# Six directional passes of 16 rows on 96 partitions become six of 12 rows on 128 partitions

## The edit

Chunks have 12 rows in place of 16, so six passes cover rows 0 to 71 on partitions 0 to 95. Partitions 96 to 127 hold the last 24 rows: pass ch works there on channels 32 * (ch // 2) to 32 * (ch // 2) + 31 and on rows 72 + 12 * (ch % 2) onward. Each pass still has 24 taps. The input comes from a padded copy of x, in two loads a pass, which replaces the zeroed edge rows; the normalisation is split into up to three pieces where the two lane groups have different edges. Per-channel weights are held in three layouts of 128 lanes. TensorE's first-image matmuls use 128x128 diagonal matrices that are loaded (1.4 MB) and not computed. The weighted sum of the extra lanes is copied by ScalarE to the partitions of its channels (accs), and its high part is made after the sixth pass. The constants of the interleaving are set anew.

```diff
-CR = 16
-NCH = H // CR
+CR = 12
+NCH = 6
+SPARE = 32
+LANES = C + SPARE
+SP0, NSPARE = NCH * CR, 2
+CHUNKS = NCH + NSPARE
+NST = H // CR
...
-XSTAT = CR * W // BANK
+XSTAT = 3
+XSTATS = NST * XSTAT
+SB = CR * W // XSTAT
...
-LEAD = 8
-EARLY_TAPS = 8
-UNIT_USES, UNIT_AT = 20, AT_ROWS + 8
+LEAD = 9
+EARLY_TAPS = 10
+UNIT_USES, UNIT_AT = 17, AT_ROWS + 5
 assert UNIT_AT + (LEAD - 2) * UNIT_USES <= AT_E
-SUMS_AFTER = (0, 0, 0, 1, 1, 1)
+SUMS_AFTER = (0, 0, 1, 1, 1, 1)
...
+        acc = nc.alloc_sbuf_tensor_at("acc", [LANES, CR, W], F32, offset=s0)
 
         x1 = sb("x1", [C + 1, N])
-        xin = sb("xin", [C, 2, XR, XP])
-        feat = sb("feat", [C, DIRS, CR * W])
+        xin = sb("xin", [LANES, 2, XR, XP])
+        feat = sb("feat", [LANES, DIRS, CR * W])
...
+        accs = nc.alloc_sbuf_tensor_at("accs", [C, NSPARE, CR, W], F32, offset=r0_)
+        diag = nc.alloc_sbuf_tensor_at("diag", [LANES, 3, KT, LANES], F32, offset=r0_)
+        assert NSPARE * CR * W * 4 <= 2 * RBYTES and 3 * KT * LANES * 4 <= 2 * RBYTES + ABYTES
...
-        feats_d = nc.dram_tensor("feats_d", (DIRS, C, N), F32, kind="Internal").ap()
+        feats_d = nc.dram_tensor("feats_d", (DIRS, NCH, LANES, CR * W), F32, kind="Internal").ap()
...
+        def third(ch):
+
+            return ch // 2
+
+        def spare(ch):
+
+            return SPARE * third(ch), SPARE * (third(ch) + 1)
...
+        def free_after(r0):
+
+            return min(NG, (r0 + CR) // GR + 1)
...
+                x, (c0, c1), r0 = image(a["xp"], b), spare(ch), SP0 + ch % 2 * CR
...
-                sp.dma_start(xin[:, q % 2, at:at + hi - lo, PAD:PAD + W],
-                             x[:, lo * W:hi * W].rearrange("c (r w) -> c r w", w=W)).then_inc(xin_loaded[q % 2], 16)
+                    sp.wait_ge(last_dir_sums, NCH)
+                into = xin[:, q % 2].rearrange("c r w -> c (r w)")
+                sp.dma_start(into[0:C], x[:, ch * CR * XP:(ch * CR + XR) * XP]).then_inc(xin_loaded[q % 2], 16)
+                sp.dma_start(into[C:LANES], x[c0:c1, r0 * XP:(r0 + XR) * XP]).then_inc(xin_loaded[q % 2], 16)
...
-                        sp.dma_start(feats_d[d, :, ch * CR * W:(ch + 1) * CR * W], feat[:, d]).then_inc(feat_stored[d], 16)
+                        sp.dma_start(feats_d[d, ch], feat[:, d]).then_inc(feat_stored[d], 16)
...
+            pool.wait_ge(x_stat, XSTATS // 2)
+            pool.dma_start(diag[:], a["diag"]).then_inc(diag_ready, 16)
...
             def norm_chunk(b, q):
+
                 ch = NCH - 1 - q
-                lo, hi = max(0, ch * CR - PAD), min(H, ch * CR + CR + PAD)
-                at = lo - (ch * CR - PAD)
                 if q == 0:
-                    act.wait_ge(gnx_small, b * GN_SMALL + GN_SMALL)
-                act.wait_ge(xin_loaded[q % 2], (b * (NCH // 2) + q // 2 + 1) * 16)
-                v = xin[:, q % 2, at:at + hi - lo, PAD:PAD + W]
-                act.activation(v, v, ACT.Identity, scale=xpar[:, 0:1], bias=xpar[:, 1:2]).then_inc(xin_ready, 1)
+                    act.wait_ge(gnx_small, b * GNX_SMALL + GNX_SMALL)
+                act.wait_ge(xin_loaded[q % 2], (b * (NCH // 2) + q // 2 + 1) * 32)
+                r0, r1 = PAD if ch == 0 else 0, XR - PAD if ch % 2 else XR
+                parts = [(0, LANES, r0, r1)]
+                if r0 > 0:
+                    parts.insert(0, (C, LANES, 0, r0))
+                if r1 < XR:
+                    parts.insert(0, (0, C, r1, XR))
+                for p0, p1, a0, a1 in parts:
+                    v, par = xin[p0:p1, q % 2, a0:a1, PAD:PAD + W], xpar[p0:p1, third(ch)]
+                    last = act.activation(v, v, ACT.Identity, scale=par[:, 0:1], bias=par[:, 1:2])
+                last.then_inc(xin_ready, 1)
...
-                    for half in range(2):
-                        act.wait_ge(last_dir_sums, 2 * q + half + 1)
-                        act.activation(feat[:, d].rearrange("p (s h n) -> p s h n", s=2, h=2)[:, half],
-                                       conv_ps[0:C, half, :, 0:TR * W], ACT.Identity).then_inc(last_dir_made, 1)
+                    act.wait_ge(last_dir_sums, q + 1)
+                    act.activation(feat[:, d].rearrange("p (h n) -> p h n", h=CR // TR), dir_ps[:, q % 2, :, 0:TR * W],
+                                   ACT.Identity).then_inc(last_dir_made, 1)
                     return
                 act.activation(feat[:, d].rearrange("p (r c) -> p r c", c=W),
                                xin[:, q % 2, PAD + dy:PAD + dy + CR, PAD + dx:PAD + dx + W],
-                               ACT.Identity, scale=first_w[d]).then_inc(tap_first, 1)
+                               ACT.Identity, scale=wt[:, third(ch), d * KT:d * KT + 1]).then_inc(tap_first, 1)
...
-                if beside[0] is not None and 0 <= n < LEAD - 2 and after % 4 == 0:
-                    unit_work(beside[0], n + 1, after // 4)
+                if beside[0] is not None and 0 <= n < LEAD - 2 and after % 3 == 0:
+                    unit_work(beside[0], n + 1, after // 3)
...
             def fg_high(b, ch):
+
+                c0, c1 = spare(ch)
                 act.wait_ge(combo, (b * NCH + ch + 1) * DIRS)
-                act.activation(rows(e_hi, ch * CR, CR), acc[:], ACT.Identity).then_inc(fg_hi, 1)
+                act.activation(rows(e_hi, ch * CR, CR), acc[0:C], ACT.Identity).then_inc(fg_hi, 1)
+                act.activation(accs[c0:c1, ch % 2], acc[C:LANES], ACT.Identity).then_inc(spare_moved, 1)
+
+            def fg_high_spare(b, t, second):
+
+                act.wait_ge(spare_moved, (b + 1) * NCH)
+                if second:
+                    act.wait_ge(fin_ready, (b - 1) * NG + free_after(SP0 + t * CR))
+                act.activation(rows(e_hi, SP0 + t * CR, CR), accs[:, t], ACT.Identity).then_inc(fg_hi, 1)
...
+            def group_norm_x(b):
+
+                st = group_norm(b, xstats, gnx_small, GNX_SMALL, gnx_ps, gnx_pow, 0, xpar[0:C], x_stat, (b + 1) * XSTATS)
+                for g in range(3):
+                    st(dve.tensor_copy(xpar[C:LANES, g, :], xpar[SPARE * g:SPARE * (g + 1), 0, :]))
...
-                    dve.scalar_tensor_tensor(out=dst, in0=src, scalar=taps_w[d](k), in1=dst,
+                    dve.scalar_tensor_tensor(out=dst, in0=src, scalar=wt[:, third(ch), d * KT + k:d * KT + k + 1], in1=dst,
...
-                st(dve.tensor_scalar(l0v[:, 8:12], l0v[:, 12:16], l0v[:, 18:19], None, ALU.mult))
+                st(dve.tensor_scalar(l0w[0:C], l0v[:, None, 12:16].broadcast_to([C, 3, DIRS]), l0v[:, 18:19], None, ALU.mult))
+                for g in range(3):
+                    st(dve.tensor_copy(l0w[C:LANES, g, :], l0w[SPARE * g:SPARE * (g + 1), 0, :]))
...
-                                dve.wait_ge(fg_ready, b * NCH + ch)
+                                dve.wait_ge(fg_ready, b * CHUNKS + ch)
+                                dve.wait_ge(spare_moved, b * NCH + ch)
                             if second:
-                                dve.wait_ge(fin_ready, (b - 1) * NG + min(NG, 2 * ch + 3))
+                                dve.wait_ge(fin_ready, (b - 1) * NG + free_after(ch * CR))
...
             def fg_low(b, ch):
-                dve.wait_ge(fg_hi, b * NCH + ch + 1)
-                dve.tensor_tensor(rows(e_lo, ch * CR, CR), acc[:], rows(e_hi, ch * CR, CR).bitcast(F32),
+                dve.wait_ge(fg_hi, b * CHUNKS + ch + 1)
+                whole = acc[0:C] if ch < NCH else accs[:, ch - NCH]
+                dve.tensor_tensor(rows(e_lo, ch * CR, CR), whole, rows(e_hi, ch * CR, CR).bitcast(F32),
                                   ALU.subtract).then_inc(fg_ready, 1)
...
+                group_norm_x(b)
                 between()
-                edge_rows(b, 0)
-                taps(b, 0, hooks=[(2, between), (6, between), (10, between)])
-                taps(b, 1, 0, EARLY_TAPS, hooks=[(2, between), (6, between)])
+                taps(b, 0, hooks=[(5, between), (11, between)])
+                taps(b, 1, 0, EARLY_TAPS, hooks=[(4, between), (9, between)])
...
-                    dve.wait_ge(tap_done, unit_taps(b, LEAD - 1, KT - 1, 0 if first_image(b) else 1))
-                    if first_image(b):
-                        dve.wait_ge(last_dir_sums, LEAD)
-                    edge_rows(b, NCH - 1)
...
-                        taps(b, u, hooks=[(n, split) for n in (1, 3, 5, 6, 8, 10, 12)])
+                        taps(b, u, hooks=[(n, split) for n in range(1, TAPS // 2 + 1)])
...
+                    for t in range(NSPARE):
+                        fg_low(b, NCH + t)
...
+                    for h in range(CR // TR):
+                        for k in range(KT):
+                            dy, dx = tap_shift(DIRS - 1, k)
+                            r0 = PAD + dy + h * TR
+                            last = pe.matmul(dir_ps[:, q % 2, h, 0:TR * W], diag[:, third(NCH - 1 - q), k, :],
+                                             xin[:, q % 2, r0:r0 + TR, PAD + dx:PAD + dx + W],
```

(65 more changed lines are left out.)

126 lines of the change are left out of this document (52 added, 74 removed).

## The program it belongs to

```python
x = x + _L0_conv_ref(_gn(x), L0_conv_w_h, L0_conv_w_v, L0_conv_w_d45, L0_conv_w_d135, L0_conv_w_att1, L0_conv_w_att2, L0_conv_w_proj)
x = x + _L1_conv_ref(_gn(x), L1_conv_temperature, L1_conv_w_qkv, L1_conv_w_proj, L1_conv_w_kv, L1_conv_w_q1, L1_conv_w_q2, L1_conv_w_kvconv, L1_conv_w_projf)
return x
```

```python
def _L0_conv_ref(x, w_h, w_v, w_d45, w_d135, w_att1, w_att2, w_proj):
    diag = jnp.eye(7, dtype=x.dtype)
    anti = jnp.fliplr(diag)
    feat_h = _dwconv(x, w_h, ((0, 0), (3, 3)))
    feat_v = _dwconv(x, w_v, ((3, 3), (0, 0)))
    feat_d45 = _dwconv(x, w_d45 * diag, ((3, 3), (3, 3)))
    feat_d135 = _dwconv(x, w_d135 * anti, ((3, 3), (3, 3)))
    feats = jnp.stack([feat_h, feat_v, feat_d45, feat_d135], axis=1)
    context = jnp.mean(feats * feats, axis=(3, 4)).reshape(x.shape[0], -1)
    hid = jax.nn.leaky_relu(context @ w_att1.T, negative_slope=0.2)
    attn = (hid @ w_att2.T).reshape(x.shape[0], 4, DIM)
    attn = jax.nn.softmax(attn, axis=1)[..., None, None]
    feat_geom = jnp.sum(attn * feats, axis=1)
    return lax.conv_general_dilated(feat_geom, w_proj, (1, 1), ((1, 1), (1, 1)), dimension_numbers=DN)

def _gn(v, G=32, eps=1e-05):
    B_, C_, H_, W_ = v.shape
    g = v.reshape(B_, G, C_ // G, H_, W_)
    m = jnp.mean(g, axis=(2, 3, 4), keepdims=True)
    s = jnp.var(g, axis=(2, 3, 4), keepdims=True)
    return ((g - m) / jnp.sqrt(s + eps)).reshape(v.shape)
```

## The kernel as it stood

| what | us |
|---|---|
| median of 3 runs | 3823.45 (3815.48 to 3824.29) |
| the profiled execution: its own time | 3822.84 |
| the profiled execution: span of the trace | 3821.3 |
| TensorE (PE) matmuls busy | 3564.4 (93%) |
| VectorE (DVE) busy | 3051.6 (80%) |
| ScalarE (ACT) busy | 1641.6 (43%) |

### Its profile

The page is one execution under the profiler, slowest core; times in us unless marked ns, Lnnn a source line. Parts: engine busy times, 40 slices in busy tenths (PEclk is TensorE's granted clock), DMA queues, the critical chain, the costliest instruction groups (busy, mean ns, idle before and its releaser), DMA issues.

```text
span 3821.3 us, 59038 instructions
## 1 busy us (share of the span) xinstructions
PE 3564.4 (93%) x22658; PEld 2966.5 (78%) x22658; DVE 3051.6 (80%) x2893; ACT 1641.6 (43%) x2728; POOL 210.6 (6%) x376
## 2 busy tenths in 40 slices
PE   4659999999999999999999999999999999999998
PEld 2348778878698687887789786987878877887877
DVE  7988989789888899789897898878997898962040
ACT  3421872148521674128721485215841187212630
POOL 1001000100001000010001000010000100000000
PEclk8879999999999999999999999999999999999999
DMA  5355222923147231652229231472316522171002
GB/s 117 99 135 135 68 67 36 225 75 80 36 101 187 70 76 38 156 134 68 67 35 226 75 80 36 101 179 70 84 38 147 142 68 66 33 178 38 1 8 31
DMA packets 164726, 344.28 MB, mean 90 GB/s; under 512 B 110336, under 2 KB 110576, under 8 KB 164432
## 3 DMA queue, kind: packets, MB, share of 16 engines
q1 hardware_dynamic: 141392, 255.36, 27.2%
q0 software_dynamic: 23040, 84.95, 10.1%
HBM read 189.27 MB, written 150.99 MB: 89 GB/s over the span
## 4 chain that ended last, share of the span: by engine, by line
PE 41%; DVE 28%; issue 19%; DMA 8%; ACT 2%; SPq 0%; DVEq 0%; POOL 0%; ACTq 0%; POOLq 0%
DVE feat L715 18%; PE banks L990 9%; PE banks L991 9%; PE banks L996 9%; DMA feat<-feats_d 7%; PE banks L1013 3%; DVE feat L853 3%; PE banks L1019 2%; PE banks L1020 2%; PE banks L1057 2%; PE banks L1003 1%; PE banks L1033 1%; DVE acc L853 1%; DVE mx L724 1%; PE banks L1026 1%
## 5 line engine op out<-in xcount | busy, mean ns | idle before, releaser
L715 DVE SCALAR_TENSOR_TENSOR feat<-xin,w,feat 96x1536 f32<-96x1536 f32 x540 | 949.1, 1806 | 2.6
L990 PE MATMUL banks<-e_hi,a_hi 96*96 96x384 f32 x1728 | 596.5, 345 | 33.8 <-DVE e_lo L753 33.8
L990 PE MATMUL banks<-e_hi,wp_hi 96*96 96x384 f32 x1728 | 590.6, 342 | 34.0 <-DVE x L811 22.3
L991 PE MATMUL banks<-e_lo,a_hi 96*96 96x384 f32 x1728 | 594.0, 344 | 0.0
L991 PE MATMUL banks<-e_lo,wp_hi 96*96 96x384 f32 x1728 | 588.7, 341 | 0.0
L715 DVE SCALAR_TENSOR_TENSOR feat<-xin,wh,feat 96x1536 f32<-96x1536 f32 x288 | 520.2, 1806 | 28.1 <-ACT feat L494 27.3
L715 DVE SCALAR_TENSOR_TENSOR feat<-xin,wv,feat 96x1536 f32<-96x1536 f32 x288 | 520.3, 1807 | 0.0
L506 ACT ACTIVATE squares<-feat 96x1536 bf16<-96x1536 f32 x192 | 285.2, 1485 | 441.4 <-DVE feat L715 439.0
L1013 PEld LDWEIGHTS banks<-mats,z 96*96 96x96 f32 x3072 | 296.3, 169 | 74.9 <-issue 50.1
L990 PEld LDWEIGHTS banks<-e_hi,a_hi 96*96 96x96 f32 x1728 | 286.3, 166 | 67.7 <-DVE e_lo L753 40.2
L996 PE MATMUL banks<-e_hi,a_lo 96*96 96x384 f32 (+1 forms) x1728 | 336.6, 339 | 0.0
(11 more groups left out here) (150 smaller groups left out, 4776.4 us busy)
## 6 DMA issues: line engine op xcount, KB each, us to landing
feats_d<-feat SPq DMA_DIRECT2D x160, 576.0 KB, 4.1
feat<-feats_d SPq DMA_DIRECT2D x160, 576.0 KB, 7.1
feat<-in_x SPq DMA_DIRECT2D x48, 576.0 KB, 6.4
res<-in_x POOLq DMA_DIRECT2D x96, 288.0 KB, 4.2
out<-x POOLq DMA_DIRECT2D x96, 288.0 KB, 2.8
out<-res POOLq DMA_DIRECT2D x96, 288.0 KB, 4.7
xin<-in_x SPq DMA_DIRECT2D x32, 792.0 KB, 8.7
xin<-in_x SPq DMA_DIRECT2D x16, 684.0 KB, 10.1
```

Source lines behind the costliest of these rows:

```text
L715: dve.scalar_tensor_tensor(out=dst, in0=src, scalar=taps_w[d](k), in1=dst, op0=ALU.mult, op1=ALU.add).then_inc(tap_done, 1)
L990: pe.matmul(dst, whi[:, t, :], rows(e_hi, a0, n, dx), start=(t == CENTRE_FIRST[0]), stop=False)
L991: pe.matmul(dst, whi[:, t, :], rows(e_lo, a0, n, dx), start=False, stop=False)
```

## A guess before measuring

It took TensorE as busy nearly all the time, so shorter taps pay fully only where TensorE waits. From 3823 us it took 38 for the first image and 33 for seven later ones: 3752 us, range 3712 to 3792.

## On the chip

Faster: a run takes 3.1% less time than it did.

| | us |
|---|---|
| before, median of 4 runs | 3822.81 (3815.48 to 3824.29) |
| after, median of 4 runs | 3701.49 (3700.21 to 3702.51) |
| ratio after / before | 0.9686, 95% interval 0.9669 to 0.9703 |
| the profiled execution after: span of the trace | 3700.9 (before 3821.3) |

The kernel became 121 us faster. That is outside the predicted range (3712 to 3792), on the fast side.

A forecast was written before the change was run, and what follows sets the result against it.

The forecast's parts named there:

- The tap and the first image's taps: VectorE's directional stage: a tap falls from 1805 to about 1407 ns; the first image's 108 taps save 43 us.
- 4 to 5 us an image from the holes and the clock: Seven later images, TensorE's idle windows before the attention convolution: VectorE arrives about 20 us earlier, -33 us in all.
- the weighted products gain nothing: First image, VectorE's weighted products: no gain, since they wait for loads of unchanged size.
- The start: First image: the larger weight load (1.4 MB) may cost some 5 us.
- The first image in all: First image, where nothing hides the directional stage: 43 us saved on taps, some 5 lost to loads, net -38 us.
- The slow rival: TensorE reaches row 64 first, waits 10 us for the last rows in each of eight images: 3865 us; slower 0.04.

## Afterwards

### Why the prediction was wrong

**The main cause of the gain.** It is the shorter tap on VectorE: 1408 ns for 1152 elements in place of 1806 for 1536, with the number of taps unchanged. With the taps of the kernel before cut to 12 of 16 rows, and nothing else changed, the kernel took 3714.8 us, a ratio of 0.9721, where the whole change has 0.9686: 2.8 of 3.1 per cent. In the seven periods in which TensorE does one image's attention while the other engines prepare the next image, that run gained 68.3 us and the change 70.0. The near match of these sums is in part chance: the change gained 15.0 us more than that run in the stage of the first block's convolution, and lost 13.7 against it in the others.

**The tap and the first image's taps: right.** 1407 ns was expected for a tap and 1408 measured. From the first tap to the last, the first image's stage took 191.0 us before and 147.4 after, 43.6 less, where 108 x 0.40 = 43 was expected. Short taps alone gave 38.3 of it; with ScalarE's instructions shortened too it was 42.6.

**The step that failed: "4 to 5 us an image from the holes and the clock".** The seven periods fell by 10.0 us each in the mean, 70.0 in all, not 33. The step took the worth of faster taps from the two largest idle windows of TensorE, just before the attention convolution, and those closed by about a third only (3.1 and 4.6 us idle became 2.1 and 3.3); their stage gave 16.3 us, half of the 33. The largest part of the gain, 4.6 us a period and 32.4 in all, lay in the stage from the maxima to the first transform, where TensorE was busy for 69.0 of 71.4 us and seemed full. There ScalarE, which empties TensorE's PSUM tiles, had to wait in its order for a tap of the other image, since it squares each direction's result after the last tap. One tap late by 2.60 us, followed by the square and a table load, left TensorE 1.93 us without a free tile, and its granted clock was 0.74 over 13.2 us. With short taps alone the square didn't wait, the clock stayed at 1.00, and the stage took 65.9 us. With long taps kept and ScalarE's pieces placed four evictions later, the stage fell from 71.4 to 67.2 us and the kernel to 3789.0 (ratio 0.9916): the place of ScalarE's work alone is worth 31 us, and what counts is where a wait falls, since the sum of ScalarE's waits for taps hardly changed (439.0 to 426.3 us). Two rows of the trace before had it, and the prediction used neither: ScalarE's squares waited 439.0 us in all for taps, and TensorE waited 13.3 us, once in each of the seven periods, for a tile that ScalarE had to empty in the first transform.

**Busy isn't at full speed.** TensorE's idle time in the seven periods fell from 108.9 to 64.8 us (lengths of 3122.4 and 3050.4 less busy times of 3013.5 and 2985.6). That is 44 of 70 us. The rest is the clock: the length of each stage times what is missing from its granted clock, summed over the seven periods, is 54.6 us before and 23.9 after, 31 less. The two together are a little more than 70, since some idle time falls into stretches at the lower clock. In the stage of the maxima the clock's part was the larger: 17.1 us less, where the idle time became 14.2 less.

**The second step that failed: "the weighted products gain nothing".** The prediction put them at nothing because their loads keep their size. VectorE sums the four directions with their weights, TensorE convolves the sum, and VectorE adds the result to x (the x1 sums). In the first image the convolution took 129.8 us before and 115.9 after, 13.9 less. TensorE had waited 12.3 us there for x1 sums, which VectorE made only after the fourth chunk. Making the first sum one chunk earlier in the kernel before gave 6.9 us in this stretch; the new layout with the old interleaving gave 4.5. In that layout the new interleaving constants, the earlier sum among them, gave the other 9.4; which of them isn't settled. Shorter taps alone left this stretch at 129.2. The same earlier sum by itself made the whole kernel slower (ratio 1.0036), because it also moved a group norm sum for which TensorE then waited, 37.7 us in place of 14.9. The step was wrong in the later periods too. There the stage of the first block's convolution and the group norms fell by 17.5 us, by 16.8 in the new layout with the old interleaving, and by 2.5 with short taps alone; the kernel before with ScalarE's pieces four evictions later has it 6.3 lower as well, so part of each figure can be scatter. TensorE waited 10.0 us there for x1 sums before and 9.5 with short taps alone, and nothing in either run of the new layout. A product on VectorE took 1811 ns in the first two and 1413 in the changed kernel. That the shorter products are the cause fits this, but no run changed them alone.

**The start: undersized.** The first tap came at 43.4 us, not 35.0: 8.3 us later where 5 were expected. (In the new layout with the old interleaving, with the same loads, it came at 40.9, so some 2.5 us of this are scatter or order.) The DMA engines are nearly full until the image's last rows for the group norm have landed, and moved 8.72 MB in place of 6.76 in the first 46 us; at the 240 GB/s or so that they reach there the surplus takes 8 us by estimate. The step counted the 1.4 MB of diagonal matrices and left out the larger att1 weights and the padded input.

**The first image in all.** It gave 50.4 us where 38 were expected (43 from the taps less 5 for the loads): 43.6 from the taps and 13.9 from the convolution, less 8.3 at the start; 1.2 lie between these stretches.

**The slow rival didn't come.** The prediction's way to end slower was that TensorE would wait for the last 24 rows, which are ready only after all six passes. It never waited for them.

**What else of the change counted.** Long pieces for the input, in the kernel before, gave a ratio of 1.0006: nothing. The new interleaving constants brought no gain that can be shown: with the old ones in the new layout the kernel took 3694.6 us (ratio 0.9671, 0.9654 to 0.9687), 6.9 less than the change. In the traces they cost 13.7 us in the seven periods and gave 7.0 in the first image. Shorter ScalarE instructions, on top of short taps, gave 14.9 us.

### What to carry to other kernels

When an engine serves two jobs in one order, price a faster third engine by the waits of that server and by how long it stops emptying for the bottleneck, not by the bottleneck's own idle time alone. Read the granted clock together with the busy share in every stage: a short wait can cost more by the clock that follows (3.4 us here) than by its length (1.93). Constants that interleave engines are tuned to durations; when a duration changes, try the old ones too, and move one at a time only with an eye on what else hangs on it.

### What the runs showed of the hardware

- A scalar_tensor_tensor of 96x1152 and one of 128x1152 both take 1408 ns, and 96x1536 takes 1806: for this operation the 32 more partitions cost nothing, and elements cost (1806 - 1408) / 384 = 1.04 ns each, which leaves 1408 - 1152 x 1.036 = 214 ns fixed. At 384 elements that gives 612 ns, and 608 to 611 were measured. The Trainium skill, "VectorE: DVE Perf Modes", section "The TRN2 errata — SBUF-src ops pay a fixed extra latency per instruction", says that operations with their source in SBUF pay a fixed cost an instruction and no constant factor. The trace agrees in kind, but with 214 ns where the section's table has 58 cycles, an estimate of 60 ns at its 0.96 GHz. The section says itself that its row comes out too short, and has 151 cycles for an addition of two fp32 tensors, an estimate of 157 ns. The measurement decides.
- Two waits of ScalarE of nearly the same length in the same stage, 2.60 and 2.40 us, ended differently for TensorE. The first, with a table load of 1.28 us behind it, left TensorE a gap of 1.93 us, and its granted clock was 0.74 over the 13.2 us around and behind it. The second left gaps of 0.31 and 1.07 us, and the clock stayed at 1.00. The table load isn't what decides: in the third period a wait of 2.72 us without one left a gap of 1.92 us, and a stretch at 1.2 GHz began there too.
- 92,161 fewer DMA packets (72565 in place of 164726) changed the kernel's time by less than could be measured (ratio 1.0006, 0.9996 to 1.0017).
